# GpSimd's Newton steps, normalising and second turn for the first unit: from the end of the first program block into the second

## The diff under test

The first block's GpSimd stream now ends with the clamp of the first tile's sums. The Newton steps, the normalising of q, the turn of k and the normalising of k for that tile are done by the regular functions of the second block, in their places in `step`, which come after the `shift_lo` of unit 1. ScalarE, VectorE and TensorE keep their streams.

```diff
-                    def first_norms():
+                    def first_clamp():
                         pool.wait_ge(ss_d.sem, ss_d.at(0, 1))
                         G.tensor_scalar(ssum[:, 0, :], ssum[:, 0, :], 1e-24, None, ALU.max).then_inc(cl_g.sem, 1)
-                        pool.wait_ge(seed_a.sem, seed_a.at(0, 0))
-                        y, s = rnorm[:, 0, :], ssum[:, 0, :]
-                        for i, c in enumerate(ROOT_STEPS):
...
-                    def first_normalise(kind):
...
-                    first_norms()
-                    first_normalise(0)
-                    first_turn(1)
-                    first_normalise(1)
+                    first_clamp()
...
                 def turn(u, t, kind, s):
-                    if not live(u) or begun(u, t):
+                    if not live(u) or begun(u, t) and kind == 0:
                         return
...
                 def norms(u, t, i):
 
-                    if not live(u) or begun(u, t):
+                    if not live(u):
                         return
...
                 def normalise(u, t, kind):
-                    if not live(u) or begun(u, t):
+                    if not live(u):
                         return
```

## The computation

```python
x = x + causal_attention_with_alibi(layernorm(x))      # 16 heads of 8
x = layernorm(x)                                        # then six layers:
for i in range(6):
    q, k, v = split(shift_tokens(x) @ Wqkv[i])          # 16 heads of 64
    q, k = l2norm(q) * q_scale[i], l2norm(k) * k_scale[i]
    q, k = rotary(q) * scale, rotary(k) / scale
    x = x + local_attention(q, k, v, window=32) @ Wo[i]
    x = x + gated_feed_forward(layernorm(shift_tokens(x)))
```

## Where the time went without the edit

| | before |
|---|---|
| time, median of 3 runs | 1670.52 us (1668.34 to 1673.65) |
| profiled execution: its time | 1671.68 us |
| profiled execution: its span | 1669.9 us |
| TensorE busy | 1621.9 us, 97% |
| VectorE busy | 1478.7 us, 89% |
| GpSimd busy | 1333.4 us, 80% |
| ScalarE busy | 1327.9 us, 80% |
| the chain that ended last | TensorE 80%, GpSimd 2%, VectorE 1%, ScalarE 1% |

### One profiled run, no edit

How to read it: one execution, slowest core, us unless ns; L and a number is a source line. 1 busy time by engine, 2 the same in 40 slices (tenths; PEclk the granted TensorE clock), 3 DMA queues, 4 the chain that set the end, 5 groups by cost and what they waited for, 6 DMA issues and landing times.

```text
span 1669.9 us, 70686 instructions
## 1 busy us (share of the span) xinstructions
PE 1621.9 (97%) x29222; PEld 1412.5 (85%) x29222; DVE 1478.7 (89%) x2314; ACT 1327.9 (80%) x2801; POOL 1333.4 (80%) x1810
## 2 busy tenths in 40 slices
PE   7999969999999999999999999999999999999997
PEld 5777647898989889898988889898898988889886
DVE  6887748999999999899999999999999999999984
ACT  6888836888878788887888788788888888888874
POOL 7777568888888888888888788888888888888870
PEclk9999979999999999999999999999999999999999
DMA  3588507566865656857566766658566567656654
GB/s 126 172 299 313 213 11 160 129 151 138 228 161 129 150 122 151 235 135 162 121 150 180 184 149 140 145 120 251 129 157 144 132 152 214 156 126 147 141 130 113
DMA packets 101407, 265.78 MB, mean 159 GB/s; under 512 B 26720, under 2 KB 34912, under 8 KB 101088
## 3 DMA queue, kind: packets, MB, share of 16 engines
q1 hardware_dynamic: 101088, 261.26, 61.9%
HBM read 45.15 MB, written 27.26 MB: 43 GB/s over the span
## 4 chain that ended last, share of the span: by engine, by line
PE 80%; POOL 2%; SPq 1%; issue 1%; DVE 1%; ACT 1%; DMA 0%; POOLq 0%; ACTq 0%; DVEq 0%
PE ps L1910 18%; PE ps L1919 14%; PE ps L1978 10%; PE ps L1934 10%; PE ps L1956 8%; PE ps L1966 5%; PE ps L2048 4%; PE ps L2035 2%; PE ps L2037 2%; PE ps L2036 2%; PE ps L1948 2%; SPq L1262 1%; PE ps L2009 1%; PE ps L1915 1%; PE ps L1989 1%
## 5 line engine op out<-in xcount | busy, mean ns | idle before, releaser
L1346 POOL TENSOR_TENSOR rot<-rot 128x512 f32<-128x512 f32 x380 | 491.4, 1309 | 43.5 <-DVE rot L1486 43.4
L1486 DVE TENSOR_TENSOR rot<-ps,rope_l 128x1024 f32<-128x1024 f32 x380 | 462.6, 1218 | 21.1 <-ACT sq L1650 13.0
L1408 POOL TENSOR_TENSOR rot<-rot,rnorm 128x1024 f32<-128x1024 f32 x190 | 361.9, 1905 | 17.7 <-POOL rnorm L1374 0.4
L1660 ACT ACTIVATE un<-ps 128x512 f32<-128x512 f32 x384 | 229.4, 597 | 105.4 <-PE ps L1910 42.3
L1910 PE MATMUL ps<-w_t,xs_hi 128*128 128x512 f32 x880 | 298.0, 419 | 3.7 <-DVE rot L1486 1.7
L1919 PE MATMUL ps<-w_t,xs_hi 128*128 128x256 f32 x1284 | 262.9, 297 | 14.2 <-PEq L375 11.0
L1650 ACT ACTIVATE sq<-ps 128x512 f32<-128x512 f32 x380 | 227.5, 599 | 48.8 <-PE ps L1910 27.4
L1472 DVE TENSOR_REDUCE ssum<-sq 128x16 f32<-128x1024 f32 x190 | 229.8, 1210 | 14.0 <-ACT sq L1650 14.0
L1934 PE MATMUL ps<-ident_s,rot 128*128 128x128 f32 x1536 | 233.9, 275 | 2.6 <-POOL rot L1408 1.1
L1919 PEld LDWEIGHTS ps<-w_t,xs_hi 128*128 128x128 f32 x1284 | 196.4, 190 | 24.6 <-issue 20.4
L1934 PEld LDWEIGHTS ps<-ident_s,rot 128*128 128x128 f32 x1536 | 179.3, 140 | 36.9 <-issue 17.3
(11 more groups left out here) (158 smaller groups left out, 3572.0 us busy)
## 6 DMA issues: line engine op xcount, KB each, us to landing
vk<-un SPq DMA_DIRECT2D x1440, 128.0 KB
w_t<-weights_dram SPq DMA_DIRECT2D x48, 512.0 KB, 6.9
weights_dram<-rot SPq DMA_DIRECT2D x12, 1024.0 KB, 5.1
weights_dram<-sq SPq DMA_DIRECT2D x24, 512.0 KB, 3.5
raw<-wqk_dram SPq DMA_DIRECT2D x24, 256.0 KB, 4.2
wvt_s<-wvt_dram SPq DMA_DIRECT2D x12, 256.0 KB, 5.2
wo_s<-wo_dram SPq DMA_DIRECT2D x12, 256.0 KB, 6.4
w_s<-w_dram SPq DMA_DIRECT2D x6, 341.0 KB, 3.5
```

Of the source, the lines that this page charges most:

```text
L1346: last = G.tensor_tensor(cos[:, :, s, :], cos[:, :, s, :], sin[:, :, 1 - s, :], ALU.add)
L1408: G.tensor_tensor(v, v, rnorm[:, t, kind * H:(kind + 1) * H, None].broadcast_to([P, H, D]), ALU.mult).then_inc(nrm_g.sem, 1)
L1486: V.tensor_tensor(dst, src[:, None, :, :].broadcast_to([P, 2, H // 2, D]), tab[:, :, None, :].broadcast_to([P, 2, H // 2, D]), ALU.mult).t ...
L1660: S.activation(un[:, (u[1] % 2) * TT + t, j // 2, (j % 2) * HALF:(j % 2 + 1) * HALF], ps[:, PJ + PJ_BANK[t][QK_BANKS + j], :], ACT.Copy).t ...
```

## Forecast, written ahead of the run

The prediction took GpSimd alone to bound the first block's end at the seam. An 8.5 us earlier start less 0.3 us for the tight fit gave 8.2 us net, likeliest time 1662.3 us, range 1659.0 to 1666.5.

## Timing with the edit

The edit saved 0.51% of the run time.

| | before | after |
|---|---|---|
| median of 17 runs each | 1674.51 us (1668.34 to 1685.87) | 1667.79 us (1662.48 to 1675.25) |
| ratio | | 0.9949 (95%: 0.9933 to 0.9965) |
| profiled execution: its time | 1671.68 us | 1667.87 us |
| profiled execution: its span | 1669.9 us | 1665.9 us |
| TensorE / GpSimd busy | 1621.9 / 1333.4 us | 1622.9 / 1333.2 us |

The change is faster by 0.51%, by the ratio 8.5 us of 1674.5 (5.9 to 11.2; the plain medians differ by 6.7). GpSimd does the same work; no engine was relieved.

What follows compares the result with a forecast made beforehand.

Steps and rivals of the forecast that it cites:

- The moved start, 8.5 us: At the seam between the blocks: with VectorE last to arrive, the first matmul starts near 218.90 us, 8.5 us earlier.
- The tail fits GpSimd's gap: Second block: GpSimd's 8.96 us tail falls into its 9.02 us wait, ending near 228.7, before the regular turn due at 228.8.
- The 0.3 us taken off for the tight fit: Second block: 0.3 us deducted from the 8.5 us gain because the tail only just fits GpSimd's gap.
- The other side, all of the tail coming back as waits, about 1672 us: Second block's first steps: late GpSimd holds up transposes, scores and rotary buffers; all 8.96 us returns, plus some reordering cost.
- The clock: TensorE after the halt: its clock, 0.50 after the long halt, may hold up after a short one; GpSimd caps the benefit.
- The size: Whole kernel: 8.2 us net, likeliest 1662.3 us; chance 0.87 for faster by over 0.3%.

## Afterwards

### Why the prediction was right

The main cause is shown: GpSimd's tail (the Newton steps, the normalising of q, the turn and the normalising of k) was the last to arrive at the meeting of the engines between the two blocks, 8.5 us after VectorE (226.55 against 218.05 us), and all engines waited for it. With the tail behind the meeting the first matmul of the second block came 0.74 us after VectorE's end in place of 9.35, and the kernel took 0.9949 of its time, 8.5 us less. With the late meeting put back by scratch work on GpSimd, and the tail left in its new place, the gain was gone (ratio 0.9993, 0.9970 to 1.0016). With the turn and normalising of k alone moved, 4.5 us of the meeting's delay and 0.30% of the time (0.07 to 0.53%) were gone. With TensorE kept busy through the long halt by 128 transposes of 64 columns, and the meeting left late, nothing was gained (1.0014).

- **The moved start, 8.5 us: right.** It was read as the distance between the ends of the last two engines, with the 0.85 us from the last end to the first matmul unchanged; it measured 8.6. In all seven traces these last steps to the first matmul took 0.74 to 0.85 us.
- **The tail fits GpSimd's gap: nearly.** The tail was to end at 228.7 us and GpSimd's regular turn to follow at about 228.8. The tail ended at 229.03 and the turn came at 229.00, 0.48 us after VectorE had its input ready (225.96 + 2.56); with the tail computed nowhere it came after 0.08. That lateness cost nothing, because GpSimd then has to wait for VectorE's sums anyway: its next operation came 12.50 us after the first matmul with the tail and 12.48 without it. With the tail computed nowhere, GpSimd idled 8.68 us before this turn and the kernel took 0.9944 (0.9920 to 0.9969) of the time before, the same as the change within the intervals. The 0.3 us taken off for the tight fit was not needed.
- **The other side, all of the tail coming back as waits, about 1672 us:** the kernel without the tail was no faster than the change beyond the intervals, so no waits of that size came back.
- **The clock: the hope was not borne out.** The prediction said that TensorE's clock might hold through a short halt, and gave this no term in the sum. It did not hold: it was 0.50 in the first 2.5 us after. Without the tail, behind a halt of 2.52 us, it fell as well, only after the first two matmuls. VectorE's first rotary multiply of the second block did come 6.87 us after the first matmul in place of 7.23, but with the late meeting put back, behind a halt of 11.19 us, it came after 6.88: that difference is not the short halt's. Further stretches at the lower clock come and go in the first two units, with a short halt as with a long one; one that stands only in the trace before cost about 1.1 us there. "TensorE: Matmul & The Clock Gate" in the Trainium skill (Part 1: The HAM clock gate) says that the same kernel shows different counts of matmuls at the lower clock from run to run, by the phase at its start. The runs agree in this: 29 runs of the kernel before had mean granted clocks of 0.986 to 0.993.
- **The size.** The sum was 8.2 us net, a ratio of 0.9951; 0.9949 was measured. That they agree so closely is partly luck, since the interval of the measured gain is 5.9 to 11.2 us. The median, 1667.79 us, lies above the stated range of 1659.0 to 1666.5 because the kernel before, run beside it, took 1674.51 us and not the 1670.52 of its first three runs: the range was set on an absolute time, and the reference moved by 4 us. On the first reference the measured ratio gives 1662.0 us, against a forecast of 1662.3.

The two profiles alone would have misled: they differ by 10 us from VectorE's end to the first unit's reciprocal root in the feed-forward part (the seam), and by only 4 at the end. The rest of the second block, from the first of these roots to the last, took 1360.9 us in the profile before and 1366.3 in the one after. But with the late meeting it took 1368.2 us in the run with scratch work and 1364.8 in the one with the 128 short transposes, and with the early meeting and no tail 1362.9. The three with a late meeting have a mean of 1364.6 us, and the two with an early one 1364.6 too. That the means are equal to a tenth is luck, with a scatter of 7 us; but nothing shows that the change touches this part. The five steps from root to root in which the pipeline enters a new layer, 149.5 us before and 155.6 after, were 155.8 with the meeting put back and 150.9 without the tail, so their length does not go with the change. The seam has means of 72.9 us in the same three traces (73.8, 72.7, 72.3) and 64.3 us in the other two (63.7, 64.8); their difference of 8.6 us is near the gain that the ratio gives (8.5). Left out of both means is the run with 72 transposes of 128 columns in the halt, which became 1.67% slower by waits far behind the meeting, in every second unit; its seam, 74.9 us, was late as well.

### What to carry to other kernels

Where all engines meet, look for the one that arrives last and by how much the next one precedes it: that distance is what moving its work behind the meeting wins at the meeting. Then look for the gap into which the work falls. Here a gap as long as the work took it for nothing, and even a lateness of 0.4 us was lost in the next wait. And judge a change of half a per cent by many runs of both kernels, or by one stretch of the trace counted from a mark ahead of the change, not by the ends of two profiles.

### What the runs showed of the hardware

- 72 idle transposes ahead of the second block, in a halt in which TensorE had nothing to do, made the kernel 1.67% slower: TensorE then waited 28.4 us in 23 places at one weight load, and steps at the start of a layer took 34 to 36 us (29 to 33.6 in the other traces). With 128 shorter transposes at the same place the ratio was 1.0014. What differs is the length of the instruction stream, 144 or 256 instructions more, and the width of the transposes. "Runtime: NRT & Kernel Launch" in the Trainium skill (Instruction fetch mechanics) says that an engine's instructions are fetched in blocks of 256 and that crossing a block's end costs something that is mostly hidden; the harmless shift by 256 fits this, the 28.4 us do not look hidden. Whether the fetch is the cause was not timed.
- TensorE's clock was at 0.50 behind a halt of 2.42 us as behind one of 11.05, and behind one of 2.91 us although it had been busy for 8.5 of the 10 us from 216 to 226. It did not always fall within the halt: behind halts of 2.52 us (the tail left out) and 3.13 us (72 transposes in the halt) the first two matmuls took 0.48 and 0.47 us in place of 0.76, at a granted clock of 1.00, and the clock was at 0.50 in the windows 221.0 to 223.5 and 230.0 to 233.0, about 1 us on.
- The same 47 steps of the second block, from its first reciprocal root of the feed-forward part to its last, took 1360.9 to 1368.2 us in six profiles (all but that with the 72 transposes), a scatter nearly the size of the gain; in the pair of before and after the difference lay at the starts of layers.
